# Output biases of the last expert layer in one 16-bit product, and tokens numbered by tile

## The diff under test

The nine rows are taken as three bf16 pieces each, of the gates and of the biases, and the nine combinations of pieces are laid along the contraction, which has 96 rows (81 of them used): gate piece i with bias piece j lies in row 32 j + 9 i + e. VectorE makes the pieces: of the biases ahead of the logits, of the gates after them. The transposes of the gates become bf16 products with the identity. Apart from that, the token in partition p and tile t gets the number 128 t + p in DRAM instead of 16 p + t, in the stored rows, the lists and the results, in all three expert stages.

```diff
@@ -1274,7 +1274,8 @@
         g.SL, g.BIAS, g.CW = ab("SL", [P, RING, 4 * P]), ab("BIAS", [P, 2, 4]), ab("CW", [P, NT, E + 1])
-        g.B2, g.CWT = ab("B2", [E + 1, D]), ab("CWT", [E + 1, NT * P])
+        g.B2, g.B2S, g.B2L = ab("B2", [3 * ROWS, D]), ab("B2S", [3 * ROWS, D], BF16), ab("B2L", [3 * ROWS, D], BF16)
+        g.CWS, g.CWT = ab("CWS", [P, NT, 3, ROWS], BF16), ab("CWT", [3 * ROWS, NT * P], BF16)
@@ -1301,7 +1302,7 @@
     same = np.tile(np.concatenate(rows), (P, 1))
-    token = np.arange(P)[:, None] * NT + np.arange(NT)[None, :] + 1
+    token = np.arange(NT)[None, :] * P + np.arange(P)[:, None] + 1
     return np.concatenate([same, token], axis=1).astype(np.float32)
@@ -1372,7 +1373,7 @@
     def store_rows(eng, src, b):
-        rows = g.rows_dram.rearrange("(p t) d -> p t d", t=NT)
+        rows = g.rows_dram.rearrange("(t p) d -> p t d", p=P)
         eng.dma_start(rows[:, BT * b:BT * (b + 1), :], src[:, BT * b:BT * (b + 1), :]).then_inc(g.rows_stored, 16)
@@ -1412,6 +1413,27 @@
                 step(dve.tensor_tensor(g.GATE[n][:], g.GATE[n][:], g.TOP[:], ALU.mult))
+
+    def pieces_of_bias(dve, step):
+
+        dve.wait_ge(g.pieces_loaded, 16)
+        step(dve.memset(g.CWS[:], 0.0))
+        for j in range(3):
+            own = slice(ROWS * j, ROWS * (j + 1))
+            for _ in range(j):
+                step(dve.tensor_copy(g.B2L[own, :], g.B2[own, :]))
+                step(dve.tensor_tensor(g.B2[own, :], g.B2[own, :], g.B2L[own, :], ALU.subtract))
+            step(dve.tensor_copy(g.B2S[own, :], g.B2[own, :]))
+
+    def pieces_of_gates(dve, step):
+
+        for i in range(3):
+            own = slice((E + 1) * i, (E + 1) * (i + 1))
+            last = dve.tensor_copy(g.CWS[:, :, :, own], g.CW[:].unsqueeze(2).broadcast_to([P, NT, 3, E + 1]))
+            if i < 2:
+                step(last)
+                step(dve.tensor_tensor(g.CW[:], g.CW[:], g.CWS[:, :, 0, own], ALU.subtract))
+        last.then_inc(g.gates_ready, 1)
@@ -1539,11 +1561,11 @@
                     at = (BT * n + 2 * p + t) * P
-                    last = pe.matmul(R.bank(("o", n, p))[:, D * t:D * (t + 1)], g.CWT[:, at:at + P], g.B2[:], start=False, stop=True)
+                    last = pe.matmul(R.bank(("o", n, p))[:, D * t:D * (t + 1)], g.CWT[:, at:at + P], g.B2S[:], start=False, stop=True)
                 R.filled(last, ("o", n, p))
...
         pe.wait_ge(g.shared_loaded, 48)
-        pe.wait_ge(g.bias_loaded, 48)
+        pe.wait_ge(g.bias_loaded, 32)
         for n in range(BLOCKS):
@@ -1558,7 +1580,7 @@
                     for t in range(BT):
-                        last = pe.transpose(R.bank(("gT", b))[0:E + 1, P * t:P * (t + 1)], g.CW[:, BT * b + t, 0:E + 1], g.IDENT[:])
+                        last = pe.matmul(R.bank(("gT", b))[0:3 * ROWS, P * t:P * (t + 1)], g.CWS[:, BT * b + t, :, :].rearrange("p j k -> p (j k)"), g.IDENTB[:], start=True, stop=True)
                     R.filled(last, ("gT", b))
@@ -1582,7 +1604,7 @@
                 sp.dma_start(g.BIAS[:], dram["bshared"]).then_inc(g.bias_loaded, 16)
-                sp.dma_start(g.B2[:], dram["b2"]).then_inc(g.bias_loaded, 16)
+                sp.dma_start(g.B2[:], dram["b2"]).then_inc(g.pieces_loaded, 16)
                 for t, name in ((g.W1, "ws1"), (g.W3, "ws3"), (g.W2, "ws2")):
@@ -1644,7 +1666,7 @@
             if layer == 1:
-                act.wait_ge(g.bias_loaded, 48)
+                act.wait_ge(g.bias_loaded, 32)
                 for n in range(BLOCKS):
@@ -1655,7 +1677,7 @@
                             R.wait_full(act, ("gT", b))
-                            R.drained(act.activation(g.CWT[:, BT * P * b:BT * P * (b + 1)], R.bank(("gT", b))[0:E + 1, :], ACT.Copy), ("gT", b))
+                            R.drained(act.activation(g.CWT[:, BT * P * b:BT * P * (b + 1)], R.bank(("gT", b))[0:3 * ROWS, :], ACT.Copy), ("gT", b))
@@ -1677,6 +1699,7 @@
                 router_weights()
+                pieces_of_bias(dve, step)
             if layer == 0 and turn == 0:
@@ -1710,7 +1733,8 @@
                 step(dve.memset(g.CW[:], 1.0))
-                dve.tensor_tensor(g.CW[:, :, 0:E], g.SCORE[:], g.BOTH[:], ALU.mult).then_inc(g.gates_ready, 1)
+                step(dve.tensor_tensor(g.CW[:, :, 0:E], g.SCORE[:], g.BOTH[:], ALU.mult))
+                pieces_of_gates(dve, step)
             places = place_pairs(dve, step)
@@ -1758,8 +1782,8 @@
         for n in range(2):
-            rows = g.y_dram[NT * P * n:NT * P * (n + 1), :].rearrange("(p t) d -> p t d", t=NT)
-            sp.dma_start(g.places[q][:, n, t:t + end - first, :], rows[:, first:end, :]).then_inc(g.g_loaded[k], 16)
+            at = (NT * n + first) * P
+            sp.dma_start(g.places[q][:, n, t:t + end - first, :], g.y_dram[at:at + (end - first) * P, :].rearrange("(t p) d -> p t d", p=P)).then_inc(g.g_loaded[k], 16)
@@ -2578,6 +2602,7 @@
         g.bias_loaded = sem("bias_loaded")
+        g.pieces_loaded = sem("pieces_loaded")
         g.squares_summed, g.squares_ready, g.rwn_ready, g.tables_ready = (sem(n) for n in ("squares_summed", "squares_ready", "rwn_ready", "tables_ready"))
@@ -2789,7 +2814,10 @@
     m["b13"] = np.concatenate([a["L1_ffn_b1"], a["L1_ffn_b3"]], axis=1).reshape(E, -1, P).transpose(2, 0, 1)
-    m["b2"] = np.concatenate([a["L1_ffn_b2"], a["L1_ffn_bs2"][None]])
+    m["b2"] = np.zeros((3, ROWS, D), f)
+    for i in range(3):
+        m["b2"][:, (E + 1) * i:(E + 1) * (i + 1)] = np.concatenate([a["L1_ffn_b2"], a["L1_ffn_bs2"][None]])
+    m["b2"] = m["b2"].reshape(3 * ROWS, D)
     m["route"] = route_constants()
```

## The program it belongs to

```python
logits = xt @ gate_w.T + gate_b
scores = jax.nn.softmax(logits, axis=-1)
top_w, top_i = jax.lax.top_k(scores, 2)
gate_dense = sum(one_hot(top_i, 8) * top_w)          # one gate per token and expert
def expert(...):
    h = silu(xt @ w1e.T + b1e) * (xt @ w3e.T + b3e)
    return h @ w2e.T + b2e
y = einsum('etd,te->td', outs, gate_dense)
z = silu(xt @ ws1.T + bs1) * (xt @ ws3.T + bs3) @ ws2.T + bs2
return y + z
```

## Where the time went without the edit

| What | Before |
|---|---|
| Median time, 3 runs | 1448.21 us |
| The profiled execution | 1446.43 us, span 1444.6 us |
| TensorE busy, over the span | 1231.0 us (85%) |
| VectorE busy, over the span | 801.8 us (56%) |
| Shared expert of layer 1, first to last product | about 1187 to 1288 us of the span |
| TensorE busy from 1190 to 1210, 1210 to 1230, 1230 to 1250, 1250 to 1270 us | 20.00 us each |
| VectorE busy in the same four stretches | 9.61, 8.41, 4.26, 4.88 us |
| Granted TensorE clock in them | 1.00 |
| DMA share in them | 0.88, then 0.00 |
| Gate transposes (line 1561), 16 records | start from 1202.0 to 1203.7 us |
| Bias products (line 1542), 32 records | start from 1219.4 to 1288.0 us |

### Profiler output for the unedited kernel

One profiled execution on the slowest core, in us unless ns is written; L12 is line 12 of the kernel. 1 busy time (PEld: TensorE's weight loads), 2 busy tenths in 40 slices (PEclk: granted clock), 3 DMA queues, 4 the chain that ended last, 5 costly groups with the idle time before them and its releaser, 6 DMA issues. The chain is left out here.

```text
span 1444.6 us, 27791 instructions
## 1 busy us (share of the span) xinstructions
PE 1231.0 (85%) x10137; PEld 986.8 (68%) x10138; DVE 801.8 (56%) x1694; ACT 532.3 (37%) x1034; POOL 481.8 (33%) x554
## 2 busy tenths in 40 slices
PE   4769989987499999748999994889999969999990
PEld 3544555554499999627999994667777745579980
DVE  5588888873533333264333334677778844225447
ACT  1446767745322222152222221445443421114440
POOL 2245444533343433114443321111232210027751
PEclk9978999998699999968999997999999989999995
DMA  6000000004611111131311114000000034002225
GB/s 223 23 1 2 1 2 2 2 2 188 252 44 51 47 47 47 55 142 48 122 47 47 47 36 142 1 9 16 9 8 9 1 111 174 0 26 94 91 74 174
DMA packets 34148, 87.34 MB, mean 60 GB/s; under 512 B 7481, under 2 KB 12370, under 8 KB 32786
## 3 DMA queue, kind: packets, MB, share of 16 engines
q1 hardware_dynamic: 19634, 46.70, 9.0%
q0 software_dynamic: 11408, 31.74, 6.7%
q10 hardware_dynamic: 3024, 7.77, 1.4%
HBM read 62.47 MB, written 23.72 MB: 60 GB/s over the span
## 5 line engine op out<-in xcount | busy, mean ns | idle before, releaser
L2037 PE MATMUL psum<-ROWS_T,PLACE_G 128*128 128x128 f32 x3120 | 373.3, 278 | 1.9 <-DVE PLACE_G L1974 1.9
L2037 PEld LDWEIGHTS psum<-ROWS_T,PLACE_G 128*128 128x128 f32 x3120 | 363.6, 194 | 2.6 <-ACT ROWS_T L1921 1.3
L1872 POOL DMA_INDIRECT results<-YS,SIDX x117 | 122.4, 1046 | 273.4 <-ACT YS L1946 262.3
L1984 DVE TENSOR_TENSOR HH<-psum,SLT 128x512 f32<-128x512 f32 x78 | 53.9, 692 | 255.7 <-PE psum L2037 255.7
L1749 POOL DMA_INDIRECT XS<-rows,IDX x117 | 117.8, 1006 | 182.8 <-DVE IDX L1473 104.5
L2049 PE MATMUL psum<-EXPERTS,HH 128*128 x624 | 147.3, 379 | 0.0
L1946 ACT ACTIVATE YS<-psum 128x256 f32<-128x256 f32 x117 | 44.9, 384 | 263.5 <-PE psum L2049 263.5
L437 DVE TENSOR_REDUCE MX<-psum 128x4 f32<-128x1024 f32 (+1 forms) x96 | 112.8, 1218 | 21.7 <-PE psum L261 12.0
L2049 PEld LDWEIGHTS psum<-EXPERTS,HH 128*128 128x128 f32 x624 | 112.8, 190 | 12.2
L1974 DVE COPY PLACE_G<-EXPERTS 128x2048 f32 x78 | 97.3, 1249 | 28.8 <-issue 27.4
L1933 ACT ACTIVATE SLT<-psum 128x512 f32<-128x512 f32 x78 | 46.6, 597 | 87.9 <-PE psum L2037 87.9
(11 more groups left out here) (383 smaller groups left out, 2243.8 us busy)
## 6 DMA issues: line engine op xcount, KB each, us to landing
EXPERTS<-in_wa SPq DMA_DIRECT2D x8, 1024.0 KB, 10.7
EXPERTS<-in_wb SPq DMA_DIRECT2D x8, 512.0 KB, 8.5
rows<-SHARED ACTq DMA_DIRECT2D x8, 512.0 KB, 5.7
WA<-in_wa SPq DMA_DIRECT2D x8, 512.0 KB, 11.0
X<-in_x SPq DMA_DIRECT2D x8, 256.0 KB, 11.2
EXPERTS<-in_ctxT SPq DMA_DIRECT2D x8, 256.0 KB, 2.6
SHARED<-results SPq DMA_DIRECT2D x4, 512.0 KB, 10.0
PLACE_J<-results SPq DMA_DIRECT2D x4, 512.0 KB, 9.5
```

The source lines that it names most:

```text
L1872: pool.indirect_dma_start(g.y_dram, bass.IndirectOffsetOnAxis(ap=g.SIDX[:, j:j + 1], axis=0), g.YS[:, j % XSLOTS, :], None).then_inc(g.y_s ...
L1984: dve.tensor_tensor(g.HH[:, c % 2, :, :].rearrange("p f t -> p (f t)"), H3[c % 2][:, 0:FH], g.SLT[:, c % 2, :, :].rearrange("p f t -> p (f ...
L2037: last = pe.matmul(bank[:, P * f:P * (f + 1)], g.WCUR[:, c % 2, n, FH * half + P * f:FH * half + P * (f + 1)], g.ROWS_T[:, c % 2, n, :], s ...
```

## Timing with the edit

The edit saved 0.97% of the run time.

| | Before | After |
|---|---|---|
| Median | 1447.96 us (1442.56 to 1449.34, 5 runs) | 1432.51 us (1431.16 to 1437.04, 5 runs) |
| Ratio, 95% interval | | 0.9903 (0.9885 to 0.9921) |
| The profiled execution, its span | 1446.43 us, 1444.6 us | 1437.04 us, 1435.2 us |

By the ratio the change is faster by 14.0 us (11.4 to 16.7), more than twice the forecast of 6.0 us; the two medians lie 15.45 us apart, inside the same interval.

The account below looks back on a forecast made before the run. TensorE was taken to bound the last layer's shared expert. From 1448.2 us, 6.6 us (bias products) and 0.6 us (gate transposes) came off and 1.2 us (1 KB runs) was added: 1442.2 us, range 1438.8 to 1445.8.

Parts of the forecast that it names:

- What bounds the kernel there: Last layer's shared expert, about 1187 to 1288 us: TensorE is the bound, so its time saved comes off the end.
- What a bias product costs: Shared expert's sixteen token tiles: bias product falls from 0.63 us to 0.15 to 0.30 us, taking off 6.6 us likeliest.
- an unhidden load: Shared expert's bf16 bias product: 0.30 us a tile, the estimate's upper end, if its weight load is still not hidden.
- The gate transposes: Sixteen gate transposes, 1.7 us before, become bf16 products: about 0.6 us less.
- VectorE's extra work: Bias and gate pieces around the logits: first HT at about 1197.5 us instead of 1193.99, hidden from TensorE.
- The price of the 1 KB runs: Row stores and token loads of all three expert passes: shorter runs cost 0.4 us a pass, 1.2 us in all.
- The rival: Three token loads and last row store at half rate, VectorE starving some 3 us a pass: about 1452 us; slower 0.03.

Follow-up runs that it names:

- second timing: The whole change run once more, unaltered, against the kernel before: 1434.60 us (6 runs), ratio 0.9920 (0.9899 to 0.9940), 11.6 us less.

## Review

### Why the prediction was wrong

The direction and the place were right, the size was not: 6.0 us less was forecast (range 2.4 to 9.4), 14.0 us were measured, and 11.6 us in a second timing. Both lie outside the range.

- **What bounds the kernel there: right.** The shared expert of the last layer is bound by TensorE, busy 20.00 of every 20 us from 1190 to 1270 us after as before, and the time saved in that stage reaches the end: 11.9 us in the stage, 11.6 and 14.0 us in the two timings of the whole.

- **What a bias product costs: the step that failed.** In each of sixteen output tiles four products with W2 are followed by one bias product. The prediction charged the bias product with its own 0.63 us, left 0.15 to 0.30 us for the bf16 one, and took the 1.92 us of the four W2 products beside it as fixed; so 6.6 us for sixteen tiles. Measured, the tile period (from the start of one W2 group to the next) fell by 0.71 us, from 2.55 to 1.84 us, 11.4 us in sixteen tiles. The bf16 product takes 0.11 us, and the untouched W2 products take 1.73 us instead of 1.92. Of the 4.8 us missed in sixteen tiles, 3.0 lie in the W2 products, which were taken as fixed, and 1.7 in the bias product, which was sized too long.

- **The main cause of the outcome** is that the nine-row product cost two things, not one. TensorE did not load its weights behind the running product when it went from 128 rows to nine and back: before, the loads of 1221.90 and 1222.53 start with their products. With the product kept in fp32 and only padded with zeros to 96 rows, the period fell from 2.55 to 2.16 us: 0.39 us a tile, 6.2 us in sixteen, with more arithmetic and not less. Then bf16 in place of fp32 at 96 rows took 0.32 us more off (2.16 to 1.84 us), 5.1 us in sixteen. In the other order bf16 alone at nine rows gives 0.41 us (2.55 to 2.14) and the rows 0.30 us, so each is worth about half. With bf16 and 64 rows the period was 2.14 us, the same as with nine. The sign was there in the trace before: in the output tiles, at every change between 128 and nine rows, the path of the weight loads stood idle for 0.33 us, and the load began together with its product, while after the change the loads at the same places run 0.11 to 0.22 us ahead. The forecast read only the rows of the products, and it spoke of an unhidden load as something that could remain after the change, not as something that the change removes.

  The runs tie this to the row count. With nine rows (fp32 and bf16) and with 64 (bf16) the load path stands idle for 0.33 us ahead of the bias product's load, and that load starts within 0.01 us of its product; with 96 rows (fp32 and bf16) it starts 0.21 to 0.22 us ahead and no idle time is listed. What TensorE does in the 0.33 us is in no trace, and the number by itself is no sign of a change of row count: in the kernel before it also stands ahead of the load at 1201.44 us (line 1525), between two products of 128 rows.

- **The gate transposes: right in kind, a little small.** The forecast for making them bf16 products was 0.6 us less; sixteen took 1.74 us before (1202.06 to the next product at 1203.80) and 0.91 us after (1204.52 to 1205.43), 0.83 us less.

- **VectorE's extra work stays hidden: right.** VectorE's first hidden values for the W2 products were forecast for 1197.5 us. They came at 1196.29 instead of 1193.99, and TensorE had no gap for them.

- **The price of the 1 KB runs: not seen.** The forecast charged 1.2 us for the new numbering of the tokens, for loads that land later. With the numbering alone the kernel took 0.9998 of the time before (0.9987 to 1.0009), 0.3 us less, with 1.9 less to 1.3 more in the interval. The charge, the author's estimate, is just inside it, but the traces do not bear out its reason. The first row store is waited for longer (20.3 to 21.4 us in five traces with the new numbering, 19.4 to 19.6 us in three with the old), and the two waits for the last loads are rather shorter (9.3 to 11.5 us together, against 11.2 to 12.6). The rival, a halved rate of loads and stores that ends at 1452 us, did not come.

Put together, 11.4 + 0.8 + 0.3 gives 12.5 us where the forecast had 6.6 + 0.6 - 1.2 = 6.0. Both timings hold it (11.4 to 16.7 and 8.7 to 14.6 us). What stays open is whether the first timing's 14.0 us holds anything beyond that; nothing more is needed to explain it. The granted clock moves single executions by amounts of this size: 1.7 us at the start of the shared expert, and 1.4 to 1.6 us at the start of the loop over the expert tiles behind it. How often either falls on an execution that was not profiled, no run shows.

### What to carry to other kernels

Price a small product by the period of the pattern that it stands in, start to start, and not by its own record: its neighbours may be paying for it. Where a product of few rows stands between products of 128 rows, look whether its weight load and the next one run ahead of their products. If they start together with them, as they did here with nine rows (with 96 rows they ran 0.11 to 0.22 us ahead), padding the contraction with zero rows is worth a try before any change of type: 96 rows gave about half of the gain here (2.55 to 2.16 us a tile in fp32), and 64 rows, in bf16, gave none (2.14 us, as with nine). And when two single profiles are compared, compare the granted clock stretch by stretch first: here it was worth 1.7 us at one place and up to 1.6 us at another. A wait for a load needs more than one pair of profiles too: one pair showed 0.27 us more where eight traces show rather less.

### What was not expected of the hardware

- A product of nine or of 64 contraction rows among products of 128 rows costs 0.30 us (bf16) more than one of 96 rows, and in fp32 nine rows cost 0.39 us more than 96, though the 96-row one does more work. Part of it (0.19 us) lies in the W2 group, whose start is 1.92 us ahead of the bias product's with nine rows and 1.73 us with 96.
- Nine and 64 rows cost the same to the hundredth of a microsecond (2.14 us a tile); where between 64 and 96 rows the step lies was not tried.
- The granted clock from 1188 to 1192 us, about the start of the shared expert, was between 0.61 and 1.00 over eight traces of nearly the same program up to there, and moved the stage by 1.7 us. What TensorE had done in the 5 us ahead of 1177 us does not sort them: it was busy there for 0.00 and 0.10 us in the two traces with 1.00, and for 0.00, 0.00, 0.00, 0.82, 1.03 and 2.92 us in the six with less.
- The granted clock where the tile loop begins was 0.64 to 0.72 in three traces and 1.00 in five, with 112.9 to 113.1 us against 111.5 us for the loop up to its last group of products.
